# Graph attention with a residual norm on one core: when weights, packs and gathers stand in the order of work

### What does this kernel compute?

```python
x_bar = jnp.mean(x, axis=0, keepdims=True)
lQ = masked_x @ Wlq
lK = x @ Wlk
lV = x @ Wlv + blv
gQ = masked_x @ Wgq
gK = x_bar @ Wgk
gV = x_bar @ Wgv + bgv
es = masked_x @ Wes
eV = masked_x @ Wev + bev
local_scores = jnp.where(adj_matrix, lQ @ lK.T * scale, -1e9)
global_scores = gQ @ gK.T * scale
max_score = jnp.maximum(jnp.max(local_scores, axis=1, keepdims=True), jnp.maximum(global_scores, es))
le = jnp.exp(local_scores - max_score)
ge = jnp.exp(global_scores - max_score)
ee = jnp.exp(es - max_score)
denom = jnp.sum(le, axis=-1, keepdims=True) + ge + ee
res = le / denom @ lV + ge / denom * gV + ee / denom * eV
out = _layernorm(x + jnp.maximum(res, masked_x), axis=-1)
```

### What was edited?

The order of loads, of gathers, and of the work on every engine is changed; no arithmetic is. The products of the weights and the first queries' transposes and keys stand behind the value loop; `starts(0)` and `slots(0)` stand two steps earlier in it; the raw weights are loaded later. Adjacency pairs 6 and 7 are loaded only when all values are stored. Three tiles instead of two are gathered by halves. `top` has two buffers and `near` one of its own, so `pack` no longer waits for `masks`. In the tile loop at most one pack stands in a step, the lists of a group are made over four steps, and the transposes of the gathered keys and their copies stand behind the product with the values. Lines that only follow from moved banks are left out.

```diff
-SPLIT = 2
+SPLIT = 3
...
-        top = sb("top", [P, G, SLOTS])
+        top = [sb(f"top{i}", [P, G, SLOTS]) for i in range(2)]
+        near = sb("near", [P, G, LISTED], F16)
...
-        near = work[:, 0:G * LISTED // 2].bitcast(F16).rearrange("p (t k) -> p t k", t=G)
...
             load_x(0)
+            load_x(1)
             load_pair(0)
-            load_x(1)
             load_pair(1)
+            load_x(2)
             load_pair(2)
-            load_x(2)
             load_pair(3)
             load_x(3)
             for t in range(3):
                 masked_in(t)
-            x_in_table(0)
-            x_in_table(1)
             for t in range(ROWS):
                 mask_in(t)
             load_pair(4)
+            x_in_table(0)
+            x_in_table(1)
+            load_pair(5)
             x_in_table(2)
             x_in_table(3)
-            load_pair(5)
+            for t in range(3):
+                own_in(t)
             for t in range(3, 6):
                 masked_in(t)
-            for t in range(3):
-                own_in(t)
+
+            sp.wait_ge(s("v_out"), 16 * HALVES)
             load_pair(6)
             load_pair(7)
-            load_pair(8)
-            load_pair(9)
 
             for n in range(TILES + 2):
                 if tile(n + 3):
@@ -273,10 +277,10 @@
                     masked_in(n + 6)
                 if tile(n + 8):
                     mask_in(n + 8)
-                if n in (2, 4, 6, 7):
-                    load_pair({2: 10, 4: 11, 6: 12, 7: 13}[n])
-                if n in (13, 14):
-                    load_pair(n + 1)
+                if n in (1, 2, 5, 6, 8, 9):
+                    load_pair({1: 8, 2: 9, 5: 10, 6: 11, 8: 12, 9: 13}[n])
+                if n in (14, 15):
+                    load_pair(n)
...
                 if t == SPLIT:
-                    pool.wait_ge(s("or1"), 6)
+                    pool.wait_ge(s("table_x"), 64)
...
             pool.wait_ge(s("idx"), 1)
             pool.wait_ge(s("vals0"), 1)
-            for t in range(SPLIT):
-                gather_half(t, 0)
+            gather_half(0, 0)
+            gather_half(1, 0)
             pool.wait_ge(s("idx_v"), 1)
-            pool.wait_ge(s("table_x"), 64)
             pool.wait_ge(s("v_out"), 16 * HALVES)
-            for t in range(SPLIT):
-                gather_half(t, 1)
+            gather_half(0, 1)
+            gather_half(1, 1)
+            pool.wait_ge(s("or1"), 6)
+            gather_half(2, 0)
+            gather_half(2, 1)
             for t in range(SPLIT, RINGS):
...
             act.dma_start(wlv[:, :, :], half(Wlv)).then_inc(s("wlv"), 16)
-            for i, a in enumerate((Wlq, Wlk, Wgq)):
-                act.dma_start(raw[i], half(a)).then_inc(s(f"raw{i}"), 16)
 
             def other_weights():
+                for i, a in enumerate((Wlq, Wlk, Wgq)):
+                    act.dma_start(raw[i], half(a)).then_inc(s(f"raw{i}"), 16)
                 act.dma_start(wgk, half(Wgk)).then_inc(s("w"), 16)
...
-                if i == 2:
-                    weight_transposed(0)
-                if i == 3:
-                    weight_transposed(1)
-                if i == 4:
-                    act.wait_ge(s("prod"), 1)
-                    a_.mul(A[:, :, :], halves(bank[6][:, :]), -SCALE).then_inc(s("prodc"), 1)
...
+            weight_transposed(0)
+            weight_transposed(1)
+            masked_transposed(0)
+            weight_transposed(2)
+            act.wait_ge(s("prod"), 1)
+            a_.mul(A[:, :, :], halves(bank[4][:, :]), -SCALE).then_inc(s("prodc"), 1)
+            act.wait_ge(s("prod"), 2)
+            a_.copy(gKT[:, :], bank[5][:, 0:H]).then_inc(s("prodc"), 1)
+            masked_keys(0)
...
+            for t in range(1, 3):
+                masked_transposed(t)
+                masked_keys(t)
...
-                if tile(n + 2):
-                    t = n + 2
-                    for h in range(H):
-                        act.wait_ge(s("xlp"), 2 * t + h + 1)
-                        if t >= 2 and h == 0:
-                            act.wait_ge(s("Sp"), t - 1)
-                        a_.copy(xTl[t % 2][:, h, :], bank[h][:, 0:LISTED]).then_inc(s("xl"), 1)
...
+                if tile(n + 2):
+                    t = n + 2
+                    for h in range(H):
+                        act.wait_ge(s("xlp"), 2 * t + h + 1)
+                        if t >= 2 and h == 0:
+                            act.wait_ge(s("Sp"), t - 1)
+                        a_.copy(xTl[t % 2][:, h, :], bank[h][:, 0:LISTED]).then_inc(s("xl"), 1)
...
-                if p >= G // 2:
-                    dve.wait_ge(s("masks"), p // (G // 2))
...
+                if p >= G:
+                    dve.wait_ge(s("decode"), (p // (G // 2) - 2) * STEPS_OF_GROUP + 1)
...
+            PACKS = {-1: 6, 0: 7, 4: 8, 5: 9, 7: 10, 8: 11, 13: 12, 14: 13, 15: 14, 16: 15}
             for n in range(-1, TILES + 1):
                 if tile(n - 1):
                     epilogue(n - 1)
@@ -718,35 +719,16 @@
                     inverse_deviation(n - 1)
                 if tile(n + 1):
                     scores(n + 1)
-                if n == -1:
-                    pack(6)
-                    pack(7)
-                elif n == 0:
-                    decode(1)
-                    compact(1)
-                    masks(1)
-                elif n == 2:
-                    select(1)
-                elif n in (1, 3, 5, 6):
-                    pack({1: 8, 3: 9, 5: 10, 6: 11}[n])
-                elif n == 7:
-                    decode(2)
-                elif n == 8:
-                    compact(2)
-                elif n == 9:
-                    masks(2)
-                elif n == 11:
-                    select(2)
-                elif n in (12, 13, 14, 15):
-                    pack(n)
-                elif n == 16:
-                    decode(3)
-                elif n == 17:
-                    compact(3)
-                elif n == 18:
-                    masks(3)
-                elif n == 20:
-                    select(3)
+                if n in PACKS:
+                    pack(PACKS[n])
+                if n in (1, 9, 17):
+                    decode(1 + n // 8)
+                elif n in (2, 10, 18):
+                    compact(1 + n // 8)
+                elif n in (3, 11, 19):
+                    masks(1 + n // 8)
+                elif n in (4, 12, 20):
+                    select(1 + n // 8)
...
+                if i == 9:
+                    starts(0)
                 if i == 11:
-                    starts(0)
-                if i == 13:
                     slots(0)
...
+            pe.wait_ge(s("vc"), HALVES)
+            weight_transposed(0)
+            weight_transposed(1)
+            masked_transposed(0)
+            weight_transposed(2)
+            pe.wait_ge(s("wTc"), 2)
+            for d in range(H):
+                for c in range(H):
+                    last = t_.matmul(bank[4][:, d * D:(d + 1) * D], wT[0][:, c, d * P:(d + 1) * P],
+                                     wT[1][:, c, :], start=(c == 0), stop=(c == H - 1))
+            last.then_inc(s("prod"), 1)
+            pe.wait_ge(s("xbar"), 2)
+            pe.wait_ge(s("w"), 7 * 16)
+            for c in range(H):
+                for h in range(H):
+                    last = t_.matmul(bank[5][:, c:c + 1], wgk[:, h, c * P:(c + 1) * P], xbar[:, h, CONSTS:CONSTS + 1],
+                                     start=(h == 0), stop=(h == H - 1))
+            last.then_inc(s("prod"), 1)
+            pe.wait_ge(s("prodc"), 1)
+            masked_keys(0)
+
+            pe.wait_ge(s("wTc"), 3)
+            pe.wait_ge(s("const"), 2)
+            for h in range(H):
+                t_.matmul(bank[3][0:CONSTS + 3, 0:D], xbar[:, h, :], wgv[:, h, :], start=(h == 0), stop=False)
+            t_.matmul(bank[3][0:CONSTS + 3, 0:D], pick[0:3, :], b_rows[0:3, :], start=False, stop=True).then_inc(s("prod"), 1)
+            pe.wait_ge(s("prodc"), 2)
+            for h in range(H):
+                for c in range(H):
+                    last = t_.matmul(bank[5][:, h:h + 1], wT[2][:, c, h * P:(h + 1) * P], gKT[:, c:c + 1],
+                                     start=(c == 0), stop=(c == H - 1))
+            last.then_inc(s("prod"), 1)
+            for t in range(1, 3):
+                masked_transposed(t)
+                masked_keys(t)
             pe.wait_ge(s("prodc"), 5 + RINGS)
-            masked_transposed(2)
-            masked_keys(2)
-            pe.wait_ge(s("vc"), HALVES)
...
+                if tile(n + 3) and n + 3 >= 3:
+                    masked_transposed(n + 3)
+
+                if n in (3, 11, 19):
+                    starts(1 + n // 8)
+                elif n in (4, 12, 20):
+                    slots(1 + n // 8)
+
+                if tile(n):
+                    r = n % RINGS
+                    pe.wait_ge(s("PT"), n + 1)
+                    if n < SPLIT:
```

(101 more changed lines are left out.)

### What does the profiler show before the change?

The page is one execution under the profiler, slowest core; times in us unless marked ns, Lnnn a source line. Parts: engine busy times, 40 slices in busy tenths (PEclk is TensorE's granted clock), DMA queues, the critical chain, the costliest instruction groups (busy, mean ns, idle before and its releaser), DMA issues. The chain is left out here.

```text
span 314.8 us, 5718 instructions
## 1 busy us (share of the span) xinstructions
PE 268.7 (85%) x1628; PEld 232.1 (74%) x1628; DVE 196.2 (62%) x704; ACT 170.3 (54%) x481; POOL 151.9 (48%) x211
## 2 busy tenths in 40 slices
PE   2179999958229999899899998999999999999950
PEld 1168899746128888788788886888888888888840
DVE  0578702691997858589964588899946344344473
ACT  2143655252221476676665765666747766776641
POOL 6000000087722566667664678676746666666110
PEclk9997999997956999999999999999999999999995
DMA  7999999983771395959854549965545654654000
GB/s 257 369 371 381 366 355 374 383 258 85 256 253 32 107 263 178 297 166 289 278 159 136 150 155 278 305 171 145 163 129 165 198 164 149 184 151 138 33 17 33
DMA packets 44420, 65.65 MB, mean 209 GB/s; under 512 B 8803, under 2 KB 35174, under 8 KB 44390
## 3 DMA queue, kind: packets, MB, share of 16 engines
q1 hardware_dynamic: 31104, 38.28, 36.5%
q0 software_dynamic: 6752, 20.98, 23.0%
q10 hardware_dynamic: 6534, 6.03, 5.7%
HBM read 56.89 MB, written 12.58 MB: 221 GB/s over the span
## 5 line engine op out<-in xcount | busy, mean ns | idle before, releaser
L324 POOL DMA_INDIRECT vals<-table,idx_all x90 | 95.0, 1056 | 46.8 <-issue 28.6
L950 PE MATMUL bank<-vals,PT 128*128 128x256 f32 x192 | 48.0, 387 | 0.0
L653 DVE CUSTOM_DVE_ANT_0 SE<-bank,bias 128x448 f32<-128x448 f32 x32 | 20.0, 624 | 44.4 <-PE bank L907 36.8
L921 PE MATMUL bank<-ident,vals 128*128 128x128 f32 x192 | 27.9, 284 | 16.8 <-DMA vals<-table,idx_all 13.0
L921 PEld LDWEIGHTS bank<-ident,vals 128*128 128x128 f32 x192 | 23.3, 145 | 25.3 <-DMA vals<-table,idx_all 16.4
L950 PEld LDWEIGHTS bank<-vals,PT 128*128 128x128 f32 x192 | 37.4, 195 | 5.3
L487 ACT COPY xTl<-bank 128x320 f32<-128x320 f32 x64 | 24.3, 427 | 30.9 <-PE bank L921 30.8
L907 PE MATMUL bank<-xTl,TT 128*128 128x320 f32 x128 | 39.8, 433 | 0.0
L805 PEld LDWEIGHTS bank<-mT,A 128*128 128x128 f32 x256 | 34.2, 195 | 3.2 <-ACT mT L403 1.5
L345 POOL DMA_INDIRECT vals<-in_x,idx_all x6 | 8.0, 1334 | 59.0 <-issue 59.0
L510 ACT ACTIVATE o_t<-y,shift,rstd 128x256 f32<-128x256 f32 x32 | 19.2, 600 | 30.5 <-POOL shift L337 26.0
(11 more groups left out here) (136 smaller groups left out, 506.8 us busy)
## 6 DMA issues: line engine op xcount, KB each, us to landing
adj_area<-in_adj SPq DMA_DIRECT2D x14, 1024.0 KB, 8.1
m_row<-in_L_gnn_masked_x SPq DMA_DIRECT2D x32, 128.0 KB, 4.3
table<-held ACTq DMA_DIRECT2D x16, 256.0 KB, 6.9
table<-in_x SPq DMA_DIRECT2D x4, 1024.0 KB, 13.3
x_own<-in_x SPq DMA_DIRECT2D x32, 128.0 KB, 3.5
out_rows<-o_t SPq DMA_DIRECT2D x32, 128.0 KB, 1.7
held<-in_x SPq DMA_DIRECT2D x2, 1024.0 KB, 14.8
vals<-in_adj SPq DMA_DIRECT2D x2, 1024.0 KB, 15.5
```

What stands on the lines that cost most here:

```text
L324: g_.indirect_dma_start(out=into, out_offset=None, in_=table, in_offset=bass.IndirectOffsetOnAxis(ap=idx_all[0:FILL[c], t, c:c + 1], axis= ...
L653: v_.tensor_tensor_reduce(out=Et[:, 0:KEYS], in0=bank[2][:, 0:KEYS], in1=bias[t % 3][:, 0:KEYS], scale=1.0, scalar=3.0e38, op0=ALU.add, op ...
L921: last = t_.transpose(bank[h][:, c * P:(c + 1) * P], rows_in, ident[:, :])
L950: last = t_.matmul(bank[4][:, 0:D], PT[n % 2][:, c + 1, :], v, start=False, stop=(c == LC - 1))
```

### How long did it take before?

| | before |
|---|---|
| time, median of 3 runs | 317.13 us (317.11 to 317.87) |
| the profiled execution: its time, its span | 316.62 us, 314.8 us |
| TensorE (PE) busy | 268.7 us, 85% of the span |
| VectorE (DVE) busy | 196.2 us, 62% |
| ScalarE (ACT) busy | 170.3 us, 54% |
| GpSimd (POOL) busy | 151.9 us, 48% |
| DMA moved | 65.65 MB, mean 209 GB/s |

### What was predicted before the run?

PE's waits ahead of 160 us and its own work from 160 to 190 us were the limits. 2 to 3 us earlier keys, 10.7 us of waits and short later waits sum to 14: 317.1 - 14 = 303, predicted 304 us, 297 to 311.

### Did it help?

New time over old: 0.9643, so faster.

The changed kernel takes 304.68 us (median of 4 runs, 303.88 to 306.07), the kernel before 317.45 us beside it; the ratio is 0.9643 (95% interval 0.9592 to 0.9694). Timed again beside two of the experiments, it took 304.52 us, a ratio of 0.9624 (0.9578 to 0.9669). Experiments were timed on three chips, each with the kernel before beside them, so ratios are compared and not microseconds. The changed kernel has two profiles: the one shown here, of an execution of 306.07 us, and one from the second timing, of 303.07 us. Where they differ, both are given.

What follows compares the result with a forecast made beforehand.

Steps and rivals of the forecast that it cites:

- The time: Whole kernel: 317.1 - 14 = 303 us, likeliest 304 us, as the crowded start may return a microsecond; faster 0.88.
- the tail behind it: Behind the value loop: the removed products come back, 11 us, plus round trips like the 1.27 us before masked keys.
- the sum: Whole kernel: 2 to 3 us at the first keys, 10.7 us of waits, one or two short later waits; 14 us.
- Where PE arrives: Head of the tile loop: PE reaches the first tile's keys at about 70 us instead of 72.38, 2 to 3 us gained.
- loop end: Value loop: ends near 54 us instead of 66, with the indices near 48 us instead of 62.08.
- Stores and gathers: Ahead of the tile loop: values land at 60 to 63 us, tile 2's keys are issued by 74 us.
- The two waits: Head of the tile loop: 8.94 us for tile 2's rows and 1.81 us for the second group's counts vanish, 10.7 us.
- The held pairs: Stores of values: the two pairs held back help them land at 60 to 63 us; no size of its own.
- The rival: Tile loop: key copies behind ScalarE's normalisation make PE wait 0.5 us in 32 steps, 16 us, ending at 320; slower 0.08.

### Why was the prediction right, and where a step of it missed?

**The main cause.** At the head of the tile loop PE waited 8.94 us for the gathered keys of the third tile (tile 2), and then 1.81 us for VectorE's counts of the second group of tiles. Both waits end, and tile 0's product with values, which ran at half the clock behind them, starts at 79.9 us instead of 95.0; 2.7 us of that are work that only moved behind the product. Three parts of the change give most of the gain together, and neither of the first two gives any by itself that can be told (the hold was not tried alone): the value loop without foreign products (earlier indices and values), the packs and lists spread over the steps (the counts no longer hold PE), and the two adjacency pairs (6 and 7, 2 MB) held back until the values are stored (earlier gathers of values). Put alone into the kernel before, the value loop gave a ratio to the time before of 0.998, the lists 0.998, the two together 0.996, and all three 0.970, against 0.962 for the whole change on the same chip. Taken out of the changed kernel one at a time they weigh differently: without the spread lists 0.996 is left, without the value loop's change 0.983 (0.9725 to 0.9937), without the hold 0.972.

**The time: right.** 304 us was forecast, 304.68 measured. The gain was given as 14 us and a likeliest 13; it was 12.8 us. That it came so close is in part luck, as errors of both signs nearly cancel: the value loop ended 2.4 us late and the tail behind it was 1.6 us shorter than put in; tile 0's product came 15.1 us earlier where the sum gave 13, and behind tile 4 some 3 to 4.5 us were given back where the sum took off one.

**Where PE arrives: right, with a wrong loop end and a shorter tail.** It was said to reach the first tile's keys at about 70 us; it did at 70.76. The value loop was put to end near 54 us and the indices near 48; they came at 56.4 and 51.5 us. A term left out is a wait of 5.25 us inside the loop: the loads of the weights are now issued by ScalarE behind its first copy of values, and the copy after them came 8.9 us later, with PE's bank still taken. Left out on the other side: PE's waits for the loads of x fell from 14.8 to 6.8 us. The removed work and its round trips then took 14.4 us (56.4 to 70.76), where 16 us lie between the two forecasts, 54 and 70 us.

**Stores and gathers: late by 3 to 6 us.** The values were said to land at 60 to 63 us and tile 2's keys to be issued by 74. The gathers of values began at 66.1 us and the last of tile 2's keys ended at 77.6 us. This cost nothing, since PE reached the place of those transposes only at 81.66 us and did not wait there.

**The two waits: right in sum, not priced for what they hide.** The sum took 8.94 us for gathers and 1.81 us for counts away. Both went. But it priced the counts at the 1.81 us that the trace showed, and these were small only because the longer wait hid them. With the old order of packs and lists put back alone into the changed kernel, PE waited 12.48 us for the counts and the time was 315.09 us (ratio 0.996). With the value loop alone changed, the wait for counts rose from 1.81 to 5.12 us and the ratio was 0.998. For a change without the spread of the lists, the same sum would have given up only 1.81 us of the gain, where some 10 us went (0.996 against 0.964): a miss of some 8 us, an estimate. That weakness of the step did not show in the total, since the change spreads the lists as well.

**The held pairs: mentioned, not priced.** They were only said to help the stores land. With the hold taken out of the changed kernel the time was 1.0% longer (0.9723 against 0.9624, 3.1 us, from two of seven executions); added to the other two parts in the kernel before, it took the ratio from 0.996 to 0.970. Stores go out on ScalarE's queue and the pairs come in on SyncE's, yet the pairs delay the stores: with value loop and lists changed and the pairs loaded early, the first gather of values started at 71.09 us, with the hold at 65.56, and the share of the 16 DMA engines from 60 to 66 us was 1.04 against 0.69. The Trainium skill ("DMA: Bandwidth & Descriptors", Issuing engines are not separate DMA queues) says that transfers started by different engines run on the same 16 DMA engines and interleave; the two shares agree.

**The rival: it happened, at a third of its price.** It was feared that copies of gathered keys, now behind the norm on ScalarE, would make PE wait 0.5 us in each of 32 steps, 16 us. PE waited for them six times, 5.0 us in all (seven times, 5.1 us, in the second profile). The longest, 1.91 us, is a chain over four engines in the changed kernel. Timelines of DVE, POOL, ACT and PE:

```profile
116.29 0.18 DVE L640 TENSOR_SCALAR idx_all<-keyg 128x24 uint32<-128x24 f32 x1
```
```profile
117.37 1.12 POOL L328 DMA_INDIRECT vals<-table,idx_all  x1 [5.29 <-DVE idx_all L640]
...
121.33 0.33 POOL L335 TENSOR_SCALAR ve<-square 128x1 f32<-128x1 f32 x1
```
```profile
123.16 0.60 ACT L503 ACTIVATE o_t<-y,shift,rstd 128x256 f32<-128x256 f32 x1 [3.28 <-POOL shift L341]
123.67 0.73 ACT L511 COPY xTl<-bank 128x320 f32<-128x320 f32 x2
```
```profile
124.45 1.39 PE L879 MATMUL bank<-xTl,TT 128*128 128x320 f32 x4 [1.91 <-ACT xTl L511]
```

The second group's indices come late, behind a pack; POOL's gathers wait for them and stand ahead of its part of the norm; ScalarE waits 3.28 us for that, with the copy behind it; and PE waits for the copy. The kernel before, whose tile 4 comes 15 us later, has these indices 1.5 us earlier:

```profile
114.80 0.18 DVE L640 TENSOR_SCALAR idx_all<-keyg 128x24 uint32<-128x24 f32 x1
```

With the old order of packs and lists put back into the changed kernel they came at 112.52 us, and POOL did not wait for them. So the later place of the second group's lists has a price of its own, which the forecast did not hold. It is a part of what is given back behind tile 4, whose product starts 15.0 us earlier than before where tile 31's starts 10.5 earlier (16.6 and 13.5 in the second profile). How large a part is not shown. Undoing the move of the copies is no gain: with the keys put first again in the changed kernel, gathers were waited for 11.0 us and the ratio was 0.988.

**What stays open.** What the remaining parts (first loads, third tile by halves, keys behind the product) are worth one by one is not known. Together they take the ratio from 0.9699 to 0.9624 on one chip, and the two intervals touch (0.9662 to 0.9736, 0.9578 to 0.9669). The three parts in the kernel before, which has its keys first, were faster (0.970) than the whole change with keys first (0.988), on different chips; so the halves or the first loads may cost time where keys come first. The traces point to the halves: with a third tile by halves POOL issues three more gathers, and the first of tile 3 starts at 81.87 us instead of 77.28; PE then waits 2.29 us for tile 3's rows, which it did not before, and tile 4's product starts at 112.2 us instead of 108.6, though tile 0's is equal within 0.3 us. No run separates the parts. Nor was the second buffer of `top`, which lets `pack` run ahead of `masks`, tried without the others.

### What carries over to other kernels?

A wait that stands behind a longer one shows only what the longer one leaves of it; before pricing a change by the waits that it removes, take the longer away in thought and ask from the other engines' timelines when the next releaser would come. Work on which nothing in a chain of transfers depends belongs beside that chain, not ahead of it; and a load that nobody needs yet is worth trying behind the stores that others wait for, as here. When one queue of instructions serves two purposes, as POOL's gathers and norm do here, a delay of the one reaches whatever waits for the other.

### What was not expected of the hardware?

Issuing a transfer can hold the engine that issues it. The timeline of ACT in the changed kernel, where eleven transfers are issued while the loads of x and of the adjacency run:

```profile
17.43 1.48 ACTq L381 DMA_DIRECT2D PT<-in_L_gnn_Wgv  x1
18.94 1.17 ACTq L382 DMA_DIRECT2D wevx<-in_L_gnn_Wev  x1
20.14 0.49 ACTq L383 DMA_DIRECT2D wes_raw<-in_L_gnn_Wes  x1
20.66 2.53 ACTq L385 DMA_DIRECT2D b_rows<-in_L_gnn_bgv  x1
...
23.80 0.59 ACT L395 COPY held<-bank 128x512 f32<-128x512 f32 x1 [8.90 <-issue]
```

Most issues took 0.24 to 0.51 us, but three took 1.17 to 2.53 us, the last of these for a single row of 1 KB; in the kernel before the same row's issue took 0.58 us, at 9.77 us. The copy of values stood 8.90 us behind the copy before it, and PE waited 5.25 us for it. What made those issues long was not tested.

Gathers of 128 rows on POOL mostly cost the same to issue for half rows of 1 KB (1.02 us at 66.14 us in the changed kernel) as for whole rows of 2 KB (1.02 us at 118.79 us), with 0.30 us to the next; the first three of the kernel took 1.33 to 2.00 us. A tile by halves so takes six issues instead of three, some 4 us more of POOL (an estimate: three times 1.3 us).
